# First scores of the upper heads in a bank of their own, and a norm by addition and product

**Profile.** One profiled execution on the slowest core, in us unless ns is written; L12 is line 12 of the kernel. 1 busy time (PEld: TensorE's weight loads), 2 busy tenths in 40 slices (PEclk: granted clock), 3 DMA queues, 4 the chain that ended last, 5 costly groups with the idle time before them and its releaser, 6 DMA issues.

```text
span 365.6 us, 15361 instructions
## 1 busy us (share of the span) xinstructions
PE 314.5 (86%) x5630; PEld 237.9 (65%) x5630; DVE 287.3 (79%) x1031; ACT 241.1 (66%) x604; POOL 267.5 (73%) x349
## 2 busy tenths in 40 slices
PE   3879789989998999999998976876987999999970
PEld 1626557657766766766775745554965999998960
DVE  7685778889999998989999899977678666666640
ACT  3643878988888989899898974645443555555530
POOL 6472952753976988998998977677667777777771
PEclk9965999999999999999999998886899999999996
DMA  5343252343323243323221121143124434333210
GB/s 115 102 131 115 83 141 81 116 130 84 110 85 113 81 137 97 100 95 106 72 71 51 50 99 37 50 130 100 49 77 128 139 109 117 109 106 91 72 40 0
DMA packets 47157, 34.01 MB, mean 93 GB/s; under 512 B 9800, under 2 KB 42955, under 8 KB 47083
## 3 DMA queue, kind: packets, MB, share of 16 engines
q1 hardware_dynamic: 42440, 23.90, 23.3%
q0 software_dynamic: 4352, 9.00, 7.3%
q10 hardware_dynamic: 292, 0.13, 0.2%
HBM read 17.13 MB, written 10.04 MB: 74 GB/s over the span
## 4 chain that ended last, share of the span: by engine, by line
PE 45%; POOL 21%; DVE 11%; issue 9%; ACT 7%; SPq 2%; DMA 1%; POOLq 0%; ACTq 0%; DVEq 0%
PE m L1344 10%; POOL records L403 10%; PE sc L1254 9%; PE sc L1132 4%; POOL xn L378 3%; PE pv L1207 3%; PE m L1306 3%; DVE mx L987 3%; POOL XR L389 2%; PE sc L1142 2%; PE pv L1213 2%; PE sc L1246 2%; PE m L1341 2%; PE sc L1125 2%; ACT PT L601 2%
## 5 line engine op out<-in xcount | busy, mean ns | idle before, releaser
L987 DVE TENSOR_REDUCE mx<-sc 128x8 f32<-128x512 f32 x128 | 82.2, 684 | 19.2 <-PE sc L1142 18.9
L474 POOL DMA_INDIRECT out<-fo,rr x71 | 69.6, 980 | 22.8 <-issue 21.1
L403 POOL DMA_INDIRECT records<-XR,pos x64 | 63.4, 991 | 19.0 <-issue 16.3
L599 ACT ACTIVATE PT<-sc 128x512 f32<-128x512 f32 x64 | 38.1, 595 | 26.3 <-issue 20.0
L1344 PE MATMUL m<-w,fgT 128*128 x284 | 50.5, 301 | 0.1
L1254 PE MATMUL sc<-fxT,w1s 128*128 128x128 f32 x284 | 45.6, 285 | 4.6 <-DVE w1s L975 4.0
L1207 PE MATMUL pv<-PT,V 128*32 128x64 f32 x2048 | 44.0, 227 | 5.5 <-DVE XR L999 3.8
L1058 DVE SCALAR_TENSOR_TENSOR fo<-m,rr 128x128 f32<-128x128 f32 x71 | 24.8, 350 | 29.7 <-PE m L1344 29.7
L378 POOL TENSOR_SCALAR xn<-XC,mv,rstd 128x128 f32<-128x128 f32 x56 | 44.3, 801 | 0.0
L581 ACT ACTIVATE fxT<-sc 128x128 f32<-128x128 f32 x71 | 19.7, 277 | 35.3 <-PE sc L1246 35.0
L1254 PEld LDWEIGHTS sc<-fxT,w1s 128*128 128x128 f32 x284 | 38.6, 197 | 6.7 <-ACT fxT L581 4.5
(11 more groups left out here) (208 smaller groups left out, 700.5 us busy)
## 6 DMA issues: line engine op xcount, KB each, us to landing
rr<-records SPq DMA_DIRECT2D x71, 72.0 KB, 1.9
XC<-in_x SPq DMA_DIRECT2D x16, 256.0 KB, 4.7
C<-in_ctx SPq DMA_DIRECT2D x16, 256.0 KB, 4.1
Qd<-Qf SPq DMA_DIRECT2D x64, 64.0 KB, 2.4
Kd<-kb SPq DMA_DIRECT2D x64, 32.0 KB
w<-in_L_ffn_W SPq DMA_DIRECT2D x16, 128.0 KB, 2.8
out<-fo,rr POOLq DMA_INDIRECT x71, 2.3
w1l<-in_L_ffn_W SPq DMA_DIRECT2D x8, 128.0 KB, 3.9
```

The source lines that it names most:

```text
L403: nc.gpsimd.indirect_dma_start(out=records, out_offset=bass.IndirectOffsetOnAxis(ap=pos[:, u:u + 1], axis=0), in_=XR[:, u, :], in_offset=N ...
L474: nc.gpsimd.indirect_dma_start(out=out_rows, out_offset=bass.IndirectOffsetOnAxis(ap=rr[q][:, R_ID:R_ID + 1].bitcast(U32), axis=0), in_=fo ...
L599: nc.scalar.activation(pt[:, 0:2], sc[:, 0:2, 256:512], ACT.Exp)
L987: nc.vector.tensor_reduce(mx[c % 2][:, t:t + 2, HI * u:HI * u + HI], sc[:, t:t + 2, 0:256].rearrange("p t (i k) -> p t i k", i=HI), AX_X, ...
```

**Old kernel.**

- time, median of 3 runs: 365.87 us (364.94 to 366.56)
- the profiled execution: 367.4 us, span 365.6 us
- TensorE (PE) busy: 314.5 us (86%)
- VectorE (DVE) busy: 287.3 us (79%)
- ScalarE (ACT) busy: 241.1 us (66%)
- GpSimd (POOL) busy: 267.5 us (73%)

**Computes.**

```python
x = x + tanh(g_xattn) * attention(layernorm(x), ctx, ctx, W_q, b_q, ..., W_o, b_o)
x = x + tanh(g_ffn) * experts(layernorm(x), w_red, wg, W1, b1, W2, b2)
# attention: softmax(q k^T / sqrt(8)) v for 16 heads, then W_o
# experts: gates = softmax((h w_red) normalised(wg)^T); expert = argmax; gelu(h W1[e] + b1[e]) W2[e] + b2[e], times the gate
```

**Modification.** The first scores of the upper two row tiles (t = 2, 3) go to a bank of their own, `hi`, and the bank that `m2` had is given up for it: the transposed maxima and the gate's scores move to the free columns of `sc[:, 2]` and `sc[:, 3]`. TensorE issues tile t = 2 of the first scores ahead of the second scores, and the rest behind them. ScalarE takes the upper exponential first, without a wait for a reduction, and the lower one after the lower reduction. ScalarE's copies `mS` and `xwT` and TensorE's transpositions for them stand earlier in their slots. The reciprocals of the softmax sums are written to columns of the bank `pv`, and the next value products wait for the product that reads them. GpSimd negates the mean once a group and normalises with addition and multiplication.

```diff
-        rec = sb("rec", [P, 2 * CU, 2])
-        m0, m1, m2 = (pb(n, [P, 512]) for n in ("m0", "m1", "m2"))
+        m0, m1 = (pb(n, [P, 512]) for n in ("m0", "m1"))
+        rec = pv[:, 400:416].rearrange("p (a l) -> p a l", l=2)
+        hi = pb("hi", [P, 2, 256])
+        m2, m2x = sc[:, 2, 0:256], sc[:, 3, 0:P]
...
# GpSimd
+                    nc.gpsimd.tensor_scalar(nmean[:, :], mv[c % 2][:, :, 0], -1.0, None, ALU.mult).then_inc(nmean_ok, 1)
...
+                pool.wait_ge(nmean_ok, c - 1)
                 pool.wait_ge(xT_ps, c)
                 for u in range(CU):
-                    i = nc.gpsimd.tensor_scalar(xn[:, u, :], XC[c % 3][:, u, :], mv[c % 2][:, u, 0:1], rstd[:, u:u + 1],
-                                                ALU.subtract, ALU.mult)
+                    i = nc.gpsimd.tensor_scalar(xn[:, u, :], XC[c % 3][:, u, :], nmean[:, u:u + 1], rstd[:, u:u + 1],
+                                                ALU.add, ALU.mult)
...
# ScalarE, one slot
                     act.wait_ge(s2_ps, n + 1)
-                    act.wait_ge(mxa_ok, min(k - LAG1 + 1, NU))
                     if n >= 2:
                         act.wait_ge(pv_ps, pv_turn(n - 2 + LAGV))
-                    nc.scalar.activation(pt[:, 0:2], sc[:, 0:2, 256:512], ACT.Exp)
-                    act.wait_ge(mx_ok, min(k - LAG1 + 1, NU))
-                    nc.scalar.activation(pt[:, 2:4], sc[:, 2:4, 256:512], ACT.Exp).then_inc(pt_ok, 1)
+                    nc.scalar.activation(pt[:, 2:4], sc[:, 2:4, 256:512], ACT.Exp).then_inc(pth_ok, 1)
+                    act.wait_ge(mxa_ok, min(k - LAG1 + 1, NU))
+                    nc.scalar.activation(pt[:, 0:2], sc[:, 0:2, 256:512], ACT.Exp).then_inc(pt_ok, 1)
+                if j == 0 and 2 <= s < NC + 2:
+                    ... (mS, from further down in the slot)
+                if j == 3 and 1 <= s < NC + 1:
+                    ... (xwT, from further down in the slot)
...
# VectorE
-                    for t, done in ((0, mxa_ok), (2, mx_ok)):
+                    for t, src, done in ((0, sc[:, 0:2, 0:256], mxa_ok), (2, hi[:, :, :], mx_ok)):
...
+                if j == 0 and 2 <= s < NC + 2:
+                    x_logits(s - 2)
...
-                if j == 1 and 2 <= s < NC + 2:
-                    x_logits(s - 2)
...
# TensorE
-            def scores1(n):
+            def scores1(n, tiles):
                 c = n // CU
-                for t in range(RT):
+                for t in tiles:
                     for b in range(2):
                         r, o = block_of(t, b)
-                        m = nc.tensor.matmul(sc[o, t, 0:256].rearrange("p (i k) -> p i k", i=HI),
+                        to = sc[o, t, 0:256] if t < 2 else hi[o, t - 2, :]
+                        m = nc.tensor.matmul(to.rearrange("p (i k) -> p i k", i=HI),
                                              qb[c % 2][r, tokens(n, b)], Kd[c % 2][r, :, tokens(n, b)],
                                              start=True, stop=True, skip_group_check=True)
-                m.then_inc(s1_ps, 1)
+                return m
...
+            def peaks_first(k):
...
                     if n:
                         pe.wait_ge(mx_ok, n)
-                    scores1(n)
+                    scores1(n, (2,)).then_inc(s1h_ps, 1)
+
+            def peaks(k):
+                n = k - LAG1
+                if 0 <= n < NU:
+                    if n and k < LAG2:
+                        pe.wait_ge(mxa_ok, n)
+                    scores1(n, (0, 1))
+                    pe.wait_ge(s1h_ps, n + 1)
+                    scores1(n, (3,)).then_inc(s1_ps, 1)
...
# TensorE, scores(k)
-                    pe.wait_ge(mx_ok, min(k - LAG1, NU))
+                    if j == 1 or n == 0:
+                        pe.wait_ge(mS_ok, min(s - 1, NC))
+                        pe.wait_ge(lgx_ok, min(s - 1, NC))
+                    if j == 0:
+                        pe.wait_ge(xwT_ok, min(s - 1, NC))
+                    pe.wait_ge(mxa_ok, min(k - LAG1, NU))
                     scores2(n)
...
# TensorE, values(k)
                     if n >= 1:
-                        pe.wait_ge(tv_ok, n)
+                        pe.wait_ge(nv_ok, n)
...
# TensorE, x_logits(c)
+                if CU * c + 2 * CU - 1 >= LAG2:
+                    pe.wait_ge(pth_ok, CU * c + 2 * CU - LAG2)
...
# TensorE, the slots
             for k in range(SLOTS):
                 s, j = k // CU, k % CU
+                peaks_first(k)
                 scores(k)
                 peaks(k)
...
+                if j == 0 and 2 <= s < NC + 2:
+                    ... (the transpositions to m2x and m2, from behind those of the next group's rows)
```

More of the change, by code:

```diff
@@ L120, in gated_block @@
         st, mv = sb("st", [P, CU, 6]), [sb(f"mv{i}", [P, CU, 2]) for i in range(2)]
-        ve, rstd = sb("ve", [P, CU]), sb("rstd", [P, CU])
+        ve, rstd, nmean = sb("ve", [P, CU]), sb("rstd", [P, CU]), sb("nmean", [P, CU])
         std = [sb(f"std{i}", [P, CU]) for i in range(3)]
@@ L183, in gated_block @@
         chain = sem("chain")
-        st_ok, mv_ok, ve_ok, rstd_ok, xn_ok, xb_ok = (
-            sem(n) for n in ("st_ok", "mv_ok", "ve_ok", "rstd_ok", "xn_ok", "xb_ok"))
+        st_ok, mv_ok, ve_ok, rstd_ok, nmean_ok, xn_ok, xb_ok = (
+            sem(n) for n in ("st_ok", "mv_ok", "ve_ok", "rstd_ok", "nmean_ok", "xn_ok", "xb_ok"))
         xT_ps, cT_ps, xT_sb, cT_sb = (sem(n) for n in ("xT_ps", "cT_ps", "xT_sb", "cT_sb"))
@@ L192, in gated_block @@
         imask_ok, par_ok, bkp_ok = sem("imask_ok"), sem("par_ok"), sem("bkp_ok")
-        s1_ps, mxa_ok, mx_ok, mT_ps, mS_ok, s2_ps, pt_ok = (sem(n) for n in ("s1_ps", "mxa_ok", "mx_ok", "mT_ps", "mS_ok", "s2_ps", "pt_ok"))
+        s1_ps, mxa_ok, mx_ok, mT_ps, mS_ok, s2_ps, pth_ok, pt_ok, s1h_ps = (
+            sem(n) for n in ("s1_ps", "mxa_ok", "mx_ok", "mT_ps", "mS_ok", "s2_ps", "pth_ok", "pt_ok", "s1h_ps"))
         pv_ps, tv_ok, rec_ok, nv_ok, ot_ok, x1_ok = (
@@ L598, in _ @@
                     pt = PT[n % 2][:, :, :].rearrange("p (t i) q -> p t (i q)", t=RT)
-                    nc.scalar.activation(pt[:, 0:2], sc[:, 0:2, 256:512], ACT.Exp)
-                    act.wait_ge(mx_ok, min(k - LAG1 + 1, NU))
-                    nc.scalar.activation(pt[:, 2:4], sc[:, 2:4, 256:512], ACT.Exp).then_inc(pt_ok, 1)
+                    nc.scalar.activation(pt[:, 2:4], sc[:, 2:4, 256:512], ACT.Exp).then_inc(pth_ok, 1)
+                    act.wait_ge(mxa_ok, min(k - LAG1 + 1, NU))
+                    nc.scalar.activation(pt[:, 0:2], sc[:, 0:2, 256:512], ACT.Exp).then_inc(pt_ok, 1)
                 if k == 7:
                     gate_weights_end()
+                if j == 0 and 2 <= s < NC + 2:
+                    act.wait_ge(mT_ps, s - 1)
+                    if s >= 4:
+                        act.wait_ge(md_ok, s - 3)
+                    nc.scalar.activation(mS[s % 2][:, :], m2[:, 0:P], ACT.Copy, scale=-1.0).then_inc(mS_ok, 1)
+                if j == 3 and 1 <= s < NC + 1:
+                    act.wait_ge(xw_ps, s)
+                    if s >= 2:
+                        act.wait_ge(xwt_ps, s - 1)
+                    nc.scalar.activation(xwT[:, :], m2[:, P:2 * P], ACT.Copy).then_inc(xwT_ok, 1)
                 if k == 0:
@@ L643, in _ @@
                     i.then_inc(v_ok, 1)
[L644 to L653, removed]
                 if k == 5:
@@ L792, in x_logits @@
                 dve.wait_ge(xwt_ps, c + 1)
-                dve.wait_ge(mS_ok, c + 1)
+                if CU * (c + 2) >= LAG2:
+                    dve.wait_ge(pth_ok, CU * (c + 2) - LAG2 + 1)
                 dve.wait_ge(std_ok, c + 1)
                 nc.vector.tensor_tensor(XR[:, CU * c:CU * c + CU, D:D + NE],
-                                        m2[:, 2 * P:3 * P].rearrange("p (u r) -> p u r", u=CU)[:, :, 0:NE],
+                                        m2x.rearrange("p (u r) -> p u r", u=CU)[:, :, 0:NE],
                                         std[c % 3][:, :].rearrange("p (u o) -> p u o", o=1).to_broadcast([P, CU, NE]),
@@ L985, in _ @@
                         dve.wait_ge(mT_ps, c - 1)
-                    for t, done in ((0, mxa_ok), (2, mx_ok)):
+                    for t, src, done in ((0, sc[:, 0:2, 0:256], mxa_ok), (2, hi[:, :, :], mx_ok)):
                         nc.vector.tensor_reduce(mx[c % 2][:, t:t + 2, HI * u:HI * u + HI],
-                                                sc[:, t:t + 2, 0:256].rearrange("p t (i k) -> p t i k", i=HI),
-                                                AX_X, ALU.max).then_inc(done, 1)
+                                                src.rearrange("p t (i k) -> p t i k", i=HI), AX_X, ALU.max).then_inc(done, 1)
                 n = k - LAGV
@@ L1135, in scores2 @@
                 m.then_inc(s2_ps, 1)
-            def scores1(n):
+            def scores1(n, tiles):
                 c = n // CU
-                for t in range(RT):
+                for t in tiles:
                     for b in range(2):
                         r, o = block_of(t, b)
```

(20 more changed lines are left out.)

**Estimate beforehand.** Four engines nearly level in attention, TensorE fullest, VectorE the next limit. Of 9 us of TensorE waits half was counted, 4 to 5 us, with GpSimd about even and reciprocals nothing: 361.5 us, range 355.5 to 367.5.

**Outcome.** New time over old: 1.0405, so slower.

The changed kernel took 380.2 us (median of 10 runs, 376.94 to 383.67) against 364.93 us before: the ratio is 1.0405 (95% interval 1.0355 to 1.0454), by which it is 14.8 us slower. The ratio leaves out executions in which the chip was in a slower state; between the plain medians the step is 15.3 us. The profiled execution took 379.73 us and its span is 378.0 us, 12.4 us more than before. In both kernels the experts' second matmuls run for about 97 us from their first to their last (first to last start: L1344 before from 256.8 to 353.8 us, L1370 after from 268.6 to 365.1 us), and they start 11.8 us later: nearly all of the loss lies in front of them, in the attention stage.

What follows compares the result with a forecast made beforehand.

Steps and rivals of the forecast that it cites:

- strongest way to a slower time: Attention stage: norm stays 0.8 us, GpSimd pays 0.3 us a group, shared-bank waits eat the gain; 369 us, slower 0.16.
- the gain of 4 to 5 us: Attention loop: TensorE's 7.3 us of waits in 140 us is 9 us over 170 us, counted half.
- the next limit: Attention loop: VectorE, busy 12 of 13 us, limits next, so only half of 9 us is counted.
- about even: GpSimd's norm: four operations saving perhaps 0.1 us each cover the extra negated mean of about 0.3 us a group.
- the pace of the sending stretch: GpSimd sets the pace once it also sends records; some 10 groups, 3 us lost if nothing else changes.
- Reciprocals in PSUM: Value products wait for the product instead of the transposition; it ends before they are due, so nothing counted.

**Why the prediction was wrong.**

The prediction was 361.5 us (355.5 to 367.5), a gain; measured were 380.2 us against 364.9 us, a loss of 14.8 us by the ratio (1.0405). The loss comes from one move of the diff: both upper row tiles of the first scores go into one PSUM bank, and that bank is taken from the maxima and the gate's scores. It costs twice, a second pass on TensorE and waits over shared banks. With the pass taken out the ratio was 1.0237, and with the sharing taken out as well 0.9981 (0.9931 to 1.0031).

**The first cause, a pass that the prediction did not count.** The upper two row tiles now have one common bank, and the kernel issues one of them in a pass of its own. TensorE's eight matmuls of the first scores used to run beside each other, with 0.25 us from their start to that of the next group; now six of them take 0.24 us and the two in front another 0.23 us, in each of 64 slots. TensorE's busy time rose from 314.5 to 328.0 us with the same number of matmuls. With the pass left out of the changed kernel, that took 372.1 us. With nothing but the pass put into the kernel before, it took 375.2 us (ratio 1.0294) and its TensorE was busy 328.1 us; but there VectorE's product with the reciprocals also ran into GpSimd's operations (418 ns instead of 300), so the 10.7 us of that run may hold more than the pass itself. The pass is worth 6 to 8 us in the changed kernel. The prediction named TensorE as busy 12.66 us of every 13 us, the fullest engine, and then counted nothing for the way its own work was reordered: it read the diff for waits and not for matmuls that stop running side by side. Two lines of the diff, which tile goes where and which tiles are issued together, held the whole term.

**The second cause, seen and mis-sized.** The prediction named waits over shared banks as part of its strongest way to a slower time, at 369 us: there they eat the gain of 4 to 5 us and no more. They cost about 9 us. The maxima and the gate's scores moved into the banks of the second scores, so TensorE waits for the upper exponential before it may write there (5.2 us from 40 to 235 us). With row tile 2's pass left out, all the waits over these banks are 12.0 us in that stretch. Giving the maxima and the gate's scores a bank of their own again, with the first scores of both upper row tiles left out to free it, then brought the time from 372.1 to 363.4 us.

Pass and sharing together make up the whole loss: taken out one after the other, they gave back 8.1 and 8.8 us by the medians, 1.7 and 2.6 hundredths by the ratios. Each without the other costs 2.4 (sharing) and at most 2.9 hundredths (pass), both together 4.1, so they overlap, and no run shows that one of them is the larger. What the last step also leaves out, row tile 3's matmuls, ran beside others.

**The gain that was forecast did not show.** The step was: TensorE stood 7.3 us in 140 us for the last exponential and the masked maxima, VectorE becomes the next limit, so half comes back, 4 to 5 us in all. That wait did shrink, and the next limit was named rightly; but it took back all of the gain. With both costs taken out, the load of the second scores' weights stood 20.2 us for VectorE's reductions, from 45 to 240 us, where it had stood 19.8 us for the last exponential before. TensorE was idle 17.6 us of the 195 us from 40 to 235 us, against 16.7 us before, and that kernel took 363.4 us, a ratio of 0.9981 to the kernel before: at most 2.5 us of gain, in a kernel that also does less work. From 60 to 200 us of the kernel before TensorE was busy 94% and VectorE 93%, nearly level, so a wait removed from the one stood for little.

**GpSimd's norm.** The prediction took GpSimd as about even and as the pace of the sending stretch. The norm fell from 798 to 439 ns, four times a group, and GpSimd's busy time by 17.4 us over the span; yet with the new norm alone the kernel before became slower, 368.4 us (ratio 1.0129), and with the old norm put back the changed kernel took 379.0 us against 380.2 us, no difference. In the changed kernel GpSimd did not set the pace. In the kernel before it may have: the chain of work that ended last ran through GpSimd for 21% of the span and through VectorE for 11%, and with the new norm alone for 1% and 26%. What the faster norm did there was to move GpSimd's next operations, mostly an addition of two SBUF tiles, onto VectorE's product of two SBUF tiles, whose mean rose from 300 to 394 ns. With the reciprocals in PSUM that product stays at 286 ns beside the new norm, so the two parts of the change belong together; no run has these two parts alone.

**Reciprocals in PSUM.** Counted as nothing, and no run shows a cost in time: with the pass and the sharing taken out and the reciprocals as changed, the kernel is as fast as before. The value products did stand 2.7 us there for the product with the reciprocals, from 45 to 240 us; in the kernel before they stood 1.6 us for VectorE in that stretch.

**What to carry to other kernels.**

Small matmuls that run beside each other cost one pass together: here eight of them on four row tiles, each row tile with a bank of its own, took 0.25 us, and two of them in a pass of their own 0.23 us. Before moving outputs into a common bank, count the passes, and list what has to move out of that bank and whom it will wait for in its new place. The step from a pass's start to the next group's, times the number of passes, is a first price; here it was 14.7 us, of which leaving the pass out gave back 6 to 8. A wait that a change removes can come back in full at the next engine of the same loop, so look at how busy that one is. And a faster operation on GpSimd is no gain in itself: look at what its successor then runs beside on VectorE.

**What the runs showed of the hardware.**

- GpSimd's operation with two per-partition scalars on 128 x 128 float32 took 792 ns as subtraction and product and 439 ns as addition and product in the changed kernel, and 798 and 455 ns in the kernel before (means from 60 to 200 us).
- Two first-score matmuls alone (32 x 64 weights, 256 columns, bf16) cost TensorE 0.23 us to the next start; eight of them over four row tiles and two column halves cost 0.25 us.
- A VectorE product of two SBUF tiles ran 1.01 us instead of 0.28 us beside a GpSimd addition of two SBUF tiles, and ended 0.15 us after it; with one input in PSUM it ran 0.29 us beside the same addition, and its mean in the changed kernel was 286 ns.
